# A graph-attention layer with a mixture of experts: four PSUM banks for the edges' sums, one for the first-layer products

## The chip, the cores and the metric

One core of a Trainium2 chip runs the whole kernel. The metric is the device time of one execution in microseconds, as a median over runs. TensorE (PE, with its weight loads as PEld) multiplies into PSUM, a memory of eight banks; VectorE (DVE), ScalarE (ACT) and GpSimd (POOL) work on SBUF and PSUM; SyncE (SP) issues most transfers. Each engine runs its own list of instructions in order, and semaphores tie the lists together.

## The reference

There are 6250 nodes with 256 features and 100000 edges, sorted by destination. The layer is attention over the edges, then a mixture of eight experts, two per node:

```python
h = jnp.einsum('ni,hid->nhd', layernorm(x), W)          # 4 heads of 64
e = leaky(h[src] . a_src + h[dst] . a_dst)              # one score per edge and head
alpha = softmax of e over the edges of each dst
x = x + (segment_sum(alpha * h[src], dst)) @ W_out
t = layernorm(x)
rw, re = top_k(softmax(t @ router_w.T), 2)              # two experts per node
x = x + t + sum over e of combine[:, e] * (gelu(t @ w1[e] + b1[e]) @ w2[e] + b2[e])
```

## The kernel before

**Setup.** The nodes are cut into 50 blocks of 125. A first program normalizes the nodes, writes the table of h with one extra column per head to DRAM, and works out on the chip how the edges fall into 832 tiles of 128 edges, each tile with edges of one block. For each tile it writes small integers to a table `tab_d`: which PSUM bank takes the tile's sum, which bank is to be zeroed (column 5 of `vals`), which bank holds the block before (column 8), and the row of `acc` to which that one goes.

**Edges.** The 832 tiles run in 52 batches of 16. GpSimd gathers the rows of h of a tile's sources into one of three rings. VectorE, TensorE and ScalarE work out the softmax weights of a batch in a chain of small steps, one batch ahead. Then TensorE multiplies each tile's messages by a one-hot matrix into the bank of the tile's block (`aggregate`, L1153); the banks are taken in turn by block number. In every slot ScalarE copies the bank of the block before to its row of `acc` (L1385; to a spare row if the block isn't finished) and writes zeros into the bank that comes next (L1387), both in `evacuate`. TensorE's product of tile t waits for the zeroing of slot t-2, and through it for the product of tile t-3. At the start of a batch VectorE rescales the open bank (`rescale`, L854).

**Experts.** Three blocks make a group; there are 17. From the seventh batch on, a period of 48 slots (three batches, one tile per slot) carries the edges of later blocks and, between them, the experts of one group and the preparation of the next (output projection, residual, normalization, router). Expert e takes six slots. With s the slot of the period, `hidden(g, e+1, f)` (L1180) runs the first-layer products of the next expert for half f in slots 6e and 6e+2, six matmuls each, into one of two banks; ScalarE's `gelu` (L1411) turns the bank into `hT`; `output` (L1226) multiplies by w2 in slots 6e+1, 6e+3 and 6e+4, and VectorE adds the result to `y` (L990). The first expert of the next group has its two first-layer products in slots 42 and 44. The GELUs follow in the product's slot, except where `LATE` moves them behind the exponentials of `weigh`, which need another ScalarE table: slot 26's to 28, slot 42's to 44, slot 44's to 45. In slots 0, 16, 25 and 32 (`FIRST`) the experts' work stands ahead of the edge product, otherwise behind it. From group 12 on the preparation runs six slots later (`behind`); these are called late groups here, the others early ones.

**Banks.** Three for the edges' sums, one (`kbank`) for the small steps, two (`hb0`, `hb1`) for the first-layer products, two (`ob0`, `ob1`) for outputs. The start zeroes the sums' banks with one MEMSET (L1037).

In each slot the order on TensorE is:

```python
if s in FIRST: products(p, s)
if k == 0 and it + 1 < NBAT: d_of_edges(it + 1, 0); d_of_edges(it + 1, 1)   # L1110, waits for VectorE's one-hots (L796)
edges(it, k)                       # a small step of the next batch, then aggregate
if s not in FIRST: products(p, s)
```

Of the kernel before, what the change touches and what calls it, by code (L numbers as in the profile page):

```python
# [22 lines left out]
def gnn_ffn_kernel(nc, x, src, dst, W, attn, W_out, rw, w1, b1, w2, b2, out):  # L23
# [18 lines left out]
    RING = 3  # L42
    AB = 3
    ZW = BT * H
# [25 lines left out]
    with ExitStack() as ctx:  # L70
# [26 lines left out]
        with ExitStack() as st:  # L97
# [93 lines left out]
            with nc.Block() as block:  # L191
# [70 lines left out]
                def _(dve):  # L262
# [127 lines left out]
                    link(v.tensor_scalar(jnext[:, :], jnext[:, :], float(NB - 1), None, ALU.min))  # L390
                    for col, a, more in ((4, jj, 0.0), (5, jnext, 1.0), (8, jj, 2.0)):
                        link(v.tensor_scalar(bmod[:, :], a[:, :], more, None, ALU.add))
                        link(v.tensor_scalar(blkb[:, :], bmod[:, :], 171.0, None, ALU.mult))
                        link(v.tensor_copy(jI[:, :], blkb[:, :]))
                        link(v.tensor_scalar(jI[:, :], jI[:, :], 9, None, ALU.arith_shift_right))
                        link(v.tensor_copy(blkb[:, :], jI[:, :]))
                        link(v.scalar_tensor_tensor(blkb[:, :], blkb[:, :], -3.0, bmod[:, :], ALU.mult, ALU.add))
                        link(v.tensor_scalar(vals[:, :, col], blkb[:, :], 512.0, None, ALU.mult))
# [173 lines left out]
        with ExitStack() as st:  # L572
# [3 lines left out]
            def sem(name):  # L576
# [3 lines left out]
            aggf = agg_ps[:, :, :].rearrange("p b c -> p (b c)")  # L580
            kbank, hb0, hb1, ob0, ob1 = (st.enter_context(nc.psum_tensor(n, [P, 512], F32))
                                                for n in ("kbank", "hb0", "hb1", "ob0", "ob1"))
            hbank = [hb0, hb1]
            eT_ps = kbank[0:ZW, 0:P]
# [100 lines left out]
            with nc.Block() as block:  # L685
# [84 lines left out]
                def _(dve):  # L770
# [78 lines left out]
                    def rescale(b):  # L849
                        dve.wait_ge(S["sc"], b + 1)  # L850
                        dve.wait_ge(S["agg"], BT * b)
                        dve.wait_ge(S["zr"], BT * b - 1)
                        a = first["at"]
                        v.tensor_tensor(a, a, sc[:, :].unsqueeze(2).to_broadcast([P, H, HW]), ALU.mult).then_inc(S["rs"], 1)  # L854
# [234 lines left out]
                def _(pe):  # L1089
# [50 lines left out]
                    def aggregate(b, k):  # L1140
                        t, q = b * BT + k, k // 4
                        if k == 0:
                            if b > 0:
                                pe.wait_ge(S["rs"], b)
                            else:
                                pe.wait_ge(S["oh"], QUADS - 1)
                        elif k == 12:
                            pe.wait_ge(S["oh"], QUADS * b + QUADS + (1 if b + 1 < NBAT else 0))
                        if t == 0:
                            pe.wait_ge(S["am"], 1)  # L1150
                        elif t > 1:
                            pe.wait_ge(S["zr"], t - 1)
                        T.matmul(bank_of[k // 8][k % 8], oh[:, (4 * b + q) % OHQ, k % 4, :], rings[b % RING][:, k, :],  # L1153
                                 start=False, stop=True, skip_group_check=True).then_inc(S["agg"], 1)
# [28 lines left out]
                    def hidden(g, e, f):  # L1183
                        u, w = g % 2, size(g) * Q + size(g) * Q % 2
                        if e == 0 and f == 0:
                            pe.wait_ge(S["init"], 4)
                            pe.wait_ge(S["w1l"], NE)
                            pe.wait_ge(S["ul"], TC(g, len(parts(g)) - 1))
                        if HC(g, e, f) > 2:
                            pe.wait_ge(S["gl"], HC(g, e, f) - 2)  # L1190
                        fs = slice(f * P, (f + 1) * P)
                        exact(hbank[f][:, 0:w], [(w1h[:, e, k, fs], w1l[:, e, k, fs]) for k in range(KC)],
                              [(xTh[:, u, k, 0:w], xTl[:, u, k, 0:w]) for k in range(KC)]).then_inc(S["h1"], 1)
# [131 lines left out]
                    def products(p, s):  # L1325

                        if p is not None and 0 <= p < GROUPS:
                            experts(p, s)
                        if p is not None and p + 1 < GROUPS:
                            if s // 6 == NE - 1 and s % 6 in (0, 2):  # L1330
                                hidden(p + 1, 0, s % 6 // 2)
                            prepare(p + 1, s - behind(p + 1))
# [18 lines left out]
                def _(act):  # L1351
# [42 lines left out]
                    GELUS = [s for s in range(3 * BT) if s % 6 in (0, 2)]  # L1394
                    LATE = {26: 2, 42: 2, 44: 1}

# [9 lines left out]
                    def gelu(g, e, f):  # L1406
                        w = size(g) * Q
                        if HC(g, e, f) == 1:
                            act.wait_ge(ld_ffn, 16 * 3)
                        act.wait_ge(S["h1"], HC(g, e, f))  # L1410
                        A.activation(hT[:, e % 2, f, 0:w], hbank[f][:, 0:w], ACT.Gelu, bias=b1_sb[:, e, f:f + 1]).then_inc(S["gl"], 1)  # L1411

# [89 lines left out]
```

## Time and profile before

| | us |
|---|---|
| median of 3 runs | 1639.95 |
| lowest and highest | 1638.79, 1641.68 |
| the profiled execution | 1641.15 |
| its span | 1638.7 |
| matmuls busy (PE) | 1364.4 |
| VectorE busy | 1106.8 |
| ScalarE busy | 989.5 |
| GpSimd busy | 836.6 |

The profile is one execution. A row of the timeline gives the start in us from the span's start, the length, the engine, the line of the kernel, the operation and, in brackets, the engine's idle time just before it with what ended it. An engine's busy time says little by itself; what counts is which wait ends last in each stretch.

### The profile page before, as it was taken

The page shows a single profiled execution, that of the slowest core. Times are in us where ns is not written, and L with a number is a line of the kernel's source. Part 1 is how long each engine was busy: PE and PEld are TensorE (multiplying, and loading weights), DVE is VectorE, ACT ScalarE, POOL GpSimd, SP SyncE. Part 2 cuts the span into 40 slices and gives each one's busy share as a digit, 9 for nine tenths or more (in the row PEclk, how much of TensorE's full clock was granted, in tenths as well). Part 3 has the DMA queues.
Part 4 walks back from the last instruction along what each step waited for, and adds up shares of the span by engine and source line. Part 5 has one row for each costly group of instructions (what it writes and reads, how often), then busy time and mean ns, then how long its engine had stood idle before and what let it go on. Part 6 is the DMA issues. An engine that isn't in the chain of part 4 may idle for free.

```text
span 1638.7 us, 24809 instructions
## 1 busy us (share of the span) xinstructions
PE 1364.4 (83%) x7177; PEld 1123.4 (69%) x7177; DVE 1106.8 (68%) x3062; ACT 989.5 (60%) x2522; POOL 836.6 (51%) x886
## 2 busy tenths in 40 slices
PE   5741566588999898999898899898899888998998
PEld 3530344367777777777777777777777777777887
DVE  6522465667777776778686777676767777777643
ACT  3530444456666666767666666676666676767733
POOL 1237566655656555565555555555555555552000
PEclk9875566789999999999999999999999999999999
DMA  9354354333433343333333333343333333356000
GB/s 220 96 162 133 102 153 122 105 106 104 116 107 115 106 112 105 114 110 113 103 111 105 107 108 113 105 114 105 113 104 115 106 113 105 116 104 77 1 17 16
DMA packets 89789, 174.52 MB, mean 106 GB/s; under 512 B 22471, under 2 KB 56081, under 8 KB 89625
## 3 DMA queue, kind: packets, MB, share of 16 engines
q0 software_dynamic: 40448, 111.89, 26.1%
q1 hardware_dynamic: 48103, 60.78, 12.5%
q8 instruction: 60, 0.98, 0.2%
q14 instruction: 72, 0.59, 0.1%
q10 hardware_dynamic: 1106, 0.27, 0.1%
HBM read 159.26 MB, written 14.43 MB: 106 GB/s over the span
## 4 chain that ended last, share of the span: by engine, by line
PE 48%; ACT 16%; DVE 11%; another core or an unknown queue 9%; issue 7%; ACTq 2%; DVEq 0%
PE agg_ps L1153 16%; PE ob L1226 14%; PE hb L1180 10%; ACT agg_ps L1387 5%; ACT acc L1385 4%; DVE ring L861 2%; PE ob L1262 2%; ACT hT L1411 2%; ACT L1411 2%; DVE oh L796 2%; ACT L1398 2%; ACTq L662 1%; PE ob L1232 1%; DVE y L990 1%
## 5 line engine op out<-in xcount | busy, mean ns | idle before, releaser
L753 POOL DMA_INDIRECT ring<-table,srcE x832 | 804.6, 967 | 591.7 <-PE agg_ps L1153 284.0
L1153 PE MATMUL agg_ps<-ring,oh 128*128 128x260 f32 x1664 | 545.9, 428 | 44.0 <-ACT agg_ps L1387 30.4
L1385 ACT COPY acc<-agg_ps x831 | 307.1, 370 | 331.8 <-issue 124.1
L1226 PE MATMUL ob<-w_sb,hT 128*125 128x256 f32 x1600 | 416.3, 386 | 24.0 <-DVE y L990 13.0
L1153 PEld LDWEIGHTS agg_ps<-ring,oh 128*128 128x128 f32 x1664 | 309.0, 207 | 101.0 <-ACT agg_ps L1387 42.1
L1226 PEld LDWEIGHTS ob<-w_sb,hT 128*125 128x125 f32 x1600 | 297.6, 190 | 86.6 <-issue 19.2
L1387 ACT COPY agg_ps<-zc 128x260 f32 x832 | 314.6, 378 | 28.6 <-issue 2.3
L861 DVE TENSOR_TENSOR ring<-ring,kbank 128x1024 f32<-128x1024 f32 x208 | 244.6, 1213 | 43.2 <-ACT ring L1403 37.9
L990 DVE SCALAR_TENSOR_TENSOR y<-ob,cmb,y 125x256 f32<-125x256 f32 x400 | 188.9, 475 | 87.8 <-PE ob L1226 47.2
L1411 ACT ACTIVATE hT<-hb,b_sb 128x375 f32<-128x375 f32 (+1 forms) x272 | 153.6, 565 | 115.7 <-PE hb L1180 90.9
L1180 PE MATMUL hb<-xTh,w1l 128*128 128x376 f32 (+1 forms) x544 | 190.0, 431 | 0.0
L796 DVE TENSOR_TENSOR oh<-kbank,relE 128x512 f32<-128x512 f32 x208 | 140.9, 677 | 3.0 <-PE agg_ps L1153 2.2
L1180 PE MATMUL hb<-xTl,w1h 128*128 128x376 f32 (+1 forms) x544 | 139.1, 337 | 0.0
L1180 PE MATMUL hb<-xTh,w1h 128*128 128x376 f32 (+1 forms) x544 | 138.1, 336 | 0.0
L1180 PEld LDWEIGHTS hb<-xTh,w1l 128*128 128x128 f32 x544 | 104.4, 195 | 16.0
L1180 PEld LDWEIGHTS hb<-xTh,w1h 128*128 128x128 f32 x544 | 99.8, 193 | 0.0
L1180 PEld LDWEIGHTS hb<-xTl,w1h 128*128 128x128 f32 x544 | 99.5, 193 | 0.0
L801 DVE TENSOR_REDUCE dsum<-kbank 128x64 f32<-128x192 f32 x52 | 18.6, 357 | 115.5 <-remote 102.6
L759 POOL TENSOR_TENSOR rstd<-mv,root_ 125x3 f32<-125x3 f32 (+1 forms) x17 | 14.8, 869 | 126.0 <-DVE mv L923 125.7
L1118 PE MATMUL kbank<-ident,eC 128*64 128x128 f32 x52 | 15.9, 305 | 72.2 <-issue 41.2
L486 PE MATMUL bank<-wcat,xnT 128*125 128x264 f32 x200 | 58.2, 417 | 16.3 <-ACT xnT L549 10.1
L1110 PE MATMUL kbank<-d,OT 128*128 x832 | 29.3, 170 | 45.2 <-DVE oh L796 27.0
(285 smaller groups left out, 1436.0 us busy)
## 6 DMA issues: line engine op xcount, KB each, us to landing
OT<-relb_d SPq DMA_DIRECT2D x52, 512.0 KB
ring<-table,srcE POOLq DMA_INDIRECT x832
y<-in_x_dram SPq DMA_DIRECT2D x50, 125.0 KB
out_dram<-y SPq DMA_DIRECT2D x50, 125.0 KB
table<-hrow SPq DMA_DIRECT2D x25, 227.5 KB
acc<-in_x_dram SPq DMA_DIRECT2D x2, 1568.0 KB
acc<-in_L_ffn_w_dram SPq DMA_DIRECT2D x1, 2048.0 KB
w_sb<-in_L_ffn_w_dram SPq DMA_DIRECT2D x1, 2048.0 KB
```

The lines of the kernel that those rows point to most:

```text
L486: m = T.matmul(bank[2 + b % 3][0:Q, 0:WIDE], xnT[:, b % 2, k, :], wcat[:, k, :], start=k == 0, stop=k == KC - 1)
L753: pool.indirect_dma_start(out=rings[b % RING][:, k, :], out_offset=None, in_=table[:, :], in_offset=bass.IndirectOffsetOnAxis(ap=srcE[:, t ...
L796: v.tensor_tensor(oh[:, (4 * b + q) % OHQ], iota_ps.unsqueeze(1).to_broadcast([P, 4, P]), relE[:, t0:t0 + 4].unsqueeze(2).to_broadcast([P, ...
L861: v.tensor_tensor(m, m, al.to_broadcast([P, 4, H, DH]), ALU.mult).then_inc(S["msg"], 1)
L990: v.scalar_tensor_tensor(y[0:Q, u, i, :], o[0:Q, 0:D], cmb[0:Q, u, i, e:e + 1], y[0:Q, u, i, :], ALU.mult, ALU.add).then_inc(S["ya"], 1)
L1153: T.matmul(bank_of[k // 8][k % 8], oh[:, (4 * b + q) % OHQ, k % 4, :], rings[b % RING][:, k, :], start=False, stop=True, skip_group_check= ...
L1180: t = T.matmul(out_, a, b_, start=j == 0, stop=j == len(terms) - 1)
L1226: t = T.matmul(o[0:Q, 0:D], hT[:, e % 2, f, cols], w2_sb[:, e, f, :], start=f == 0, stop=f == KC - 1)
L1262: t = T.matmul(ob1[0:Q, j * D:(j + 1) * D], oT[:, j, k, :], wout_sb[:, k, :], start=k == 0, stop=k == KC - 1)
L1385: A.copy(row_of[h][k % 8], closed[h][k % 8]).then_inc(S["ev"], 1)
L1387: A.copy(coming[h][k % 8], zc[:, 0:1].to_broadcast([P, ROW])).then_inc(S["zr"], 1)
L1411: A.activation(hT[:, e % 2, f, 0:w], hbank[f][:, 0:w], ACT.Gelu, bias=b1_sb[:, e, f:f + 1]).then_inc(S["gl"], 1)
```

## The change

The sums take four banks in turn in place of three, and ScalarE zeroes the bank two blocks ahead of the open one. TensorE's product and VectorE's rescaling wait for a zeroing one slot older. The bank number is now a remainder by four, worked out with a shift by two. The first-layer products share one bank, so each waits for the GELU just before it in place of the one before that. The second first-layer product of the next group moves from slot 44 to slot 45, and its GELU from 45 to 46.

```diff
-    AB = 3
+    AB = 4
...
-                    for col, a, more in ((4, jj, 0.0), (5, jnext, 1.0), (8, jj, 2.0)):
+                    for col, a, more in ((4, jj, 0.0), (5, jnext, 2.0), (8, jj, 3.0)):
                         link(v.tensor_scalar(bmod[:, :], a[:, :], more, None, ALU.add))
-                        link(v.tensor_scalar(blkb[:, :], bmod[:, :], 171.0, None, ALU.mult))
-                        link(v.tensor_copy(jI[:, :], blkb[:, :]))
-                        link(v.tensor_scalar(jI[:, :], jI[:, :], 9, None, ALU.arith_shift_right))
+                        link(v.tensor_copy(jI[:, :], bmod[:, :]))
+                        link(v.tensor_scalar(jI[:, :], jI[:, :], 2, None, ALU.arith_shift_right))
                         link(v.tensor_copy(blkb[:, :], jI[:, :]))
-                        link(v.scalar_tensor_tensor(blkb[:, :], blkb[:, :], -3.0, bmod[:, :], ALU.mult, ALU.add))
+                        link(v.scalar_tensor_tensor(blkb[:, :], blkb[:, :], -float(AB), bmod[:, :], ALU.mult, ALU.add))
...
-            kbank, hb0, hb1, ob0, ob1 = (...)
-            hbank = [hb0, hb1]
+            kbank, hb, ob0, ob1 = (...)
...
-                        dve.wait_ge(S["zr"], BT * b - 1)
+                        dve.wait_ge(S["zr"], BT * b - 2)
...
-                        elif t > 1:
-                            pe.wait_ge(S["zr"], t - 1)
+                        elif t > 2:
+                            pe.wait_ge(S["zr"], t - 2)
...
-                        if HC(g, e, f) > 2:
-                            pe.wait_ge(S["gl"], HC(g, e, f) - 2)
+                        if HC(g, e, f) > 1:
+                            pe.wait_ge(S["gl"], HC(g, e, f) - 1)
...
-                            if s // 6 == NE - 1 and s % 6 in (0, 2):
-                                hidden(p + 1, 0, s % 6 // 2)
+                            if s // 6 == NE - 1 and s % 6 in (0, 3):
+                                hidden(p + 1, 0, s % 6 // 3)
...
-                    LATE = {26: 2, 42: 2, 44: 1}
+                    LATE = {26: 2, 42: 2, 44: 2}
```

## Rows read from the trace of the kernel before

**Rows 1.** Stretches: from:to, length, busy us (count) by engine, granted clock, DMA.

```profile
340.00:1563.00 1223.00, 1109.06 (x6030) 931.37 (x6029) 900.85 (x2465) 830.34 (x2074) 673.51 (x697) 0.98 0.38 104
```

**Rows 2.** TensorE's waits, 340 to 1560 us: total, times, longest us.

```profile
PE agg_ps L1153 <- ACT agg_ps L1387: 25.2, 29, 2.7
...
PE kbank L1110 <- DVE oh L796: 15.4, 11, 1.7
PE ob L1226 <- DVE y L990: 13.0, 13, 1.4
PE kbank L1118 <- DVE eC L805: 9.9, 8, 2.1
...
PE agg_ps L1153 <- issue: 6.2, 11, 1.5
...
PE agg_ps L1153 <- DVE agg_ps L854: 3.9, 8, 0.5
```

**Rows 3.** Timeline around slot 19 of an early group, 1029 to 1038 us.

```profile
1029.79 0.38 ACT L1387 COPY agg_ps<-zc 128x260 f32 x1
...
1033.70 0.38 ACT L1387 COPY agg_ps<-zc 128x260 f32 x1
...
1034.13 0.71 PE L1153 MATMUL agg_ps<-ring,oh 128*128 128x260 f32 x2 [0.99 <-ACT agg_ps L1387]
...
1035.06 0.57 ACT L1411 ACTIVATE hT<-hb,b_sb 128x375 f32<-128x375 f32 x1
...
1036.65 0.69 PE L1180 MATMUL hb<-xTh,w1l 128*128 128x376 f32 x2
```

**Rows 4.** Timeline, slot 47's edge product: the first and last of four stalls.

```profile
346.02 0.71 PE L1153 MATMUL agg_ps<-ring,oh 128*128 128x260 f32 x2 [1.52 <-issue]
...
1162.85 1.20 PE L1153 MATMUL agg_ps<-ring,oh 128*128 128x260 f32 x2 [2.04 <-ACT agg_ps L1387]
```

**Rows 5.** The page's row of the edge products, whole span.

```profile
L1153 PE MATMUL agg_ps<-ring,oh 128*128 128x260 f32 x1664 | 545.9, 428 | 44.0 <-ACT agg_ps L1387 30.4
```

**Rows 6.** Timeline, slots 44 to 0 of an early group, 994 to 1003 us.

```profile
994.75 0.60 PE L1153 MATMUL agg_ps<-ring,oh 128*128 128x260 f32 x2
...
996.21 0.60 PE L1153 MATMUL agg_ps<-ring,oh 128*128 128x260 f32 x2
...
997.29 0.57 ACT L1411 ACTIVATE hT<-hb,b_sb 128x375 f32<-128x375 f32 x1
...
997.51 0.60 PE L1153 MATMUL agg_ps<-ring,oh 128*128 128x260 f32 x2
...
1000.97 0.57 ACT L1411 ACTIVATE hT<-hb,b_sb 128x375 f32<-128x375 f32 x1 [2.07 <-PE hb L1180]
...
1002.21 0.56 PE L1110 MATMUL kbank<-d,OT 128*128 x16 [1.52 <-DVE oh L796]
```

**Rows 7.** Timeline, the same slots of a late group, 1402 to 1410 us.

```profile
1402.79 0.60 PE L1153 MATMUL agg_ps<-ring,oh 128*128 128x260 f32 x2
...
1405.59 0.57 ACT L1411 ACTIVATE hT<-hb,b_sb 128x375 f32<-128x375 f32 x1
...
1409.28 0.56 PE L1110 MATMUL kbank<-d,OT 128*128 x16 [0.65 <-DVE oh L796]
```

**Rows 8.** Timeline, slot 32's product and slot 30's GELU, early group.

```profile
1056.43 0.59 PE L1180 MATMUL hb<-xTh,w1l 128*128 128x376 f32 x2
1056.50 0.57 ACT L1411 ACTIVATE hT<-hb,b_sb 128x375 f32<-128x375 f32 x1
```

**Rows 9.** Timeline, slot 14's product and slot 12's GELU, late group.

```profile
1351.06 0.69 PE L1180 MATMUL hb<-xTh,w1l 128*128 128x376 f32 x2
...
1351.39 0.58 ACT L1411 ACTIVATE hT<-hb,b_sb 128x375 f32<-128x375 f32 x1
```

**Rows 10.** Timeline, the start's zeroing of the sums' banks.

```profile
106.53 1.34 DVE L1037 MEMSET agg_ps<- 128x1536 f32 x1 [0.32 <-issue]
```

More of the change, by code:

```diff
@@ L580, in gnn_ffn_kernel @@
             aggf = agg_ps[:, :, :].rearrange("p b c -> p (b c)")
-            kbank, hb0, hb1, ob0, ob1 = (st.enter_context(nc.psum_tensor(n, [P, 512], F32))
-                                                for n in ("kbank", "hb0", "hb1", "ob0", "ob1"))
-            hbank = [hb0, hb1]
+            kbank, hb, ob0, ob1 = (st.enter_context(nc.psum_tensor(n, [P, 512], F32)) for n in ("kbank", "hb", "ob0", "ob1"))
             eT_ps = kbank[0:ZW, 0:P]
@@ L1188, in hidden @@
                             pe.wait_ge(S["ul"], TC(g, len(parts(g)) - 1))
-                        if HC(g, e, f) > 2:
-                            pe.wait_ge(S["gl"], HC(g, e, f) - 2)
+                        if HC(g, e, f) > 1:
+                            pe.wait_ge(S["gl"], HC(g, e, f) - 1)
                         fs = slice(f * P, (f + 1) * P)
-                        exact(hbank[f][:, 0:w], [(w1h[:, e, k, fs], w1l[:, e, k, fs]) for k in range(KC)],
+                        exact(hb[:, 0:w], [(w1h[:, e, k, fs], w1l[:, e, k, fs]) for k in range(KC)],
                               [(xTh[:, u, k, 0:w], xTl[:, u, k, 0:w]) for k in range(KC)]).then_inc(S["h1"], 1)
@@ L1410, in gelu @@
                         act.wait_ge(S["h1"], HC(g, e, f))
-                        A.activation(hT[:, e % 2, f, 0:w], hbank[f][:, 0:w], ACT.Gelu, bias=b1_sb[:, e, f:f + 1]).then_inc(S["gl"], 1)
+                        A.activation(hT[:, e % 2, f, 0:w], hb[:, 0:w], ACT.Gelu, bias=b1_sb[:, e, f:f + 1]).then_inc(S["gl"], 1)
                     def prepare(g, s):
```

## The prediction

> **What bounds the kernel now.** I read the view of stretches first, then the waits of TensorE, then the timeline around each place that the change touches. In the stretch in which edges and experts run together, TensorE's matmuls are busy for 1109 of 1223 us at a granted clock of 0.98, so at the 2.4 GHz level [rows 1]. TensorE is the engine to follow, and its 114 idle us are all that a change in ordering can win there. The view of its waits says what ends them [rows 2]. Three rows belong to the edge product of L1153: 25.2 us until ScalarE's zeroing (L1387), 6.2 us put down to issue, 3.9 us until VectorE's rescaling (L854), which itself waits for a zeroing. Together 35.3 us: the pool that the first half of the change can draw on. No row there is a wait of the first-layer product (L1180) for a GELU: two banks hide it wholly.
>
> **Part one, four banks for the edges' sums.** Nothing is added per tile: ScalarE still copies one bank out and zeroes one. What moves is the wait: the product of tile t waits for the zeroing of slot t-3 and not t-2; the rescaling is relaxed by one slot as well. Slot 19 shows what that is worth [rows 3]. The product began at 1034.13, after 0.99 us idle, because the zeroing begun at 1033.70 had ended at 1034.08. The zeroing one slot earlier ended at 1030.17. With the new wait TensorE would have gone on at once. A stall of this kind goes wholly if it is shorter than the distance between two zeroings; that holds here (0.99 against 3.9 us), and two copies of 0.38 us each [rows 3] keep the distance over 0.7 everywhere. The longest stall is 2.7 [rows 2]; it arises where ScalarE was held up, and that sets the zeroings apart as well. So the pool of 35.3 us is removed in the first instance, and what counts is what is late next.
>
> Some 10.8 us of the pool stand at the end of a period: the 3.9 us of the rescaling, and 6.9 us in slot 47 of four periods, of which the first and the last are shown [rows 4]. They lie in the same knot as the new waits at slot 45 and are settled there. Elsewhere 24.4 us remain as gain. Before the experts start, the page's total of the same wait is 30.4 against 25.2 [rows 5, 2], so 5.2 us more; TensorE is not the bound there, and I take 2 of 0 to 5.2.
>
> **Part two, one bank for the first-layer products.** Every product now waits for the GELU just before it. The two products of an expert's pair stand two slots apart, the next pair four slots on, with edge and output products between; the places where the trace shows the GELU ending too late are these.
>
> *Slot 45 and the period's end, early groups (11 periods).* Before, the last product ran in slot 44. Now it stands in slot 45 behind that slot's edge and output products. From the edge product of slot 44 (994.75) one edge product takes about 0.44, and slot 45's edge plus output take 997.51 - 996.21 = 1.30, so TensorE is ready at 996.49. The GELU it waits for ran from 997.29 to 997.86 [rows 6]. New wait: 1.4 us. Queued behind it on TensorE are the products of slots 46 and 47 and the next period's first one. But 1.52 us of idle time stand right behind, before the small products of L1110 at 1002.21, and they end on VectorE's one-hot (L796), which depends on slot 45's output product, now issued earlier and not later [rows 6]. So most is covered: cost between -0.5 (all covered, the rescaling's wait gone as well) and +1.4; I take 0.3, times 11 = 3.3 us. If that cover were gone it is 15.4. The cover in total is 15.4 us over 11 waits [rows 2].
>
> *The same, late groups (3 periods).* Ready at 1402.79 + 0.44 + 1.30 = 1404.53, the GELU ends at 1406.16: 1.63 us; only 0.65 of idle time behind it [rows 7]. 1.0 each, 3 us; bounds 0.5 and 1.6.
>
> *Slot 32.* Here the product comes ahead of the edges. It began at 1056.43; the GELU of the product before ended at 1057.07 [rows 8]. Wait 0.7 in each of 11 early periods: 7.8 us. Behind it TensorE later waits for VectorE's eC (L1118) 9.9 us in 8 periods [rows 2]; that covers it if the small products' result is not late by the same amount. Between 0 and 7.8; I take 4.4, a little over the middle.
>
> *Slot 14, late groups (4).* Product at 1351.06, GELU's end at 1351.97 [rows 9]: 0.96 with a hand-over of 0.05, 3.8 us in all. Nothing idle follows. Other products of these four periods, priced by the same row, cost at most another 3.8; I take 0.5, since the outputs behind them wait for VectorE anyway (13.0 us over all [rows 2]).
>
> *Slot 20.* After slot 19's wait is gone the next product would start at 1035.66 in place of 1036.65; its GELU ends at 1035.63 [rows 3]. In this period nothing is lost. Where the margin is smaller a part comes back: 0 to 0.99 in each of 11; I take 2 us in all.
>
> *Small things.* The tail's products stand a full output product away from their GELU (0.57 [rows 8]): 0 to 0.2 each of 14, 1 us. The start's MEMSET of three banks took 1.34 [rows 10]; a fourth adds 0.45 at most. The integer form of the bank number drops three small VectorE instructions of the setup, hidden behind the gathers of the edge lists: nothing.
>
> **Sum.** -24.4 - 2 + 3.3 + 3 + 4.4 + 3.8 + 0.5 + 2 + 1.5 = -7.9 us on the profiled execution's 1641.15 us (its span of 1638.7 and 2.45 around it), 1633.3. The median of the runs shown is 1.2 below that execution, so as a median 1632. I give **1633**.
>
> The Trainium skill's page "Perfetto Trace Analysis", section "Matmuls", says that independent matmul groups should rotate through PSUM banks so that one's evacuation overlaps the next one's products. It is for the first half of this change and against the second; taken alone for the second it makes the period's end uncovered, which is the slower rival below. The trace agrees that two banks hide the GELU (no such wait in [rows 2]).
>
> One reading makes all of this less sure. The GELU at 1000.97 had waited 2.07 us for a first-layer product [rows 6], although by the record TensorE had gone from that product to the next edge product at 996.21. What ends a wait can come several us after a matmul's recorded end. The same page, section "Tensor Engine Instruction (MATMUL, LD_WEIGHTS)", says that the recorded end is estimated and that the semaphore is pushed after PSUM's acknowledgement; the row agrees that the two differ, by over 4 us here. If the hand-over of slot 45's product is late in the same way, the next period's first product waits too, which I hold in the slower rival.
>
> **The rivals.**
> 1. *The period's end isn't covered.* The products behind slot 45 on TensorE feed ScalarE and VectorE later, so the idle time at L1110 moves along and isn't filled. Price: 11 x 1.4 + 3 x 1.63 = 20.3 in place of 6.3, net +6, 1647; with a second wait of 0.6 in 14 periods (GELU at 1000.97 plus 0.57, against 1002.21 less a product of about 1.2 us) 1655. For it: TensorE's order is fixed and three engines meet there. Against it: the one-hot that ends the wait doesn't depend on the product that is moved. It decides from 1.0 us per period (14 us over 14).
> 2. *Everything is covered.* Slots 45 and 32 fall into idle time: -24.4 - 2 + 3.8 + 0.5 + 2 + 1.5 = -18.6, 1622.5. For it: 15.4 and 9.9 us of cover [rows 2]. Against it: in slot 32 the cover lies behind a chain that starts at the delayed product.
> 3. *The change doesn't do what it says*: the waits of 25.2 us go, and TensorE waits as long at VectorE's sums (13.0 us at L1226 [rows 2]) or at a GELU. Then within 3 us of 1640. For it: VectorE and ScalarE are fed by TensorE and feed it. Against it: slot 19, where nothing else was late [rows 3].
>
> **How the numbers follow.** Forecast 0.42 (own range 1626 to 1638), rival 1 0.26, rival 2 0.12, rival 3 0.20. 0.2% is 3.3 us, about what a measurement here can tell from no change. Faster: forecast nearly whole and rival 2, 0.52. Same: rival 3 and the forecast's edge, 0.21. Slower: rival 1, with a little of rival 3, 0.27. The range goes from rival 2's time, less a margin, into rival 1: 1620 to 1653.
>
> **What would show it.** The wait of L1153 for L1387 falls from 25.2 to under 5 us; if not, part one is wrong. L1180 gets waits for L1411 in slots 45, 32 and (late) 14, of 1.4, 0.7 and 0.9 us; if there are none, the second half is free and rival 2 holds. The wait of L1110 for L796 falls from 15.4 to near nothing if the cover works; if it stands and the waits at slot 45 stand too, it is rival 1. If L1226's waits for L990 grow by what L1153's lose, it is rival 3. Wrong altogether would be a wait in slot 0 of more than 1 us for the GELU of slot 46.

## Result and the profile after

The changed kernel took 1651.58 us (median of 10 runs, 1643.56 to 1655.59), the kernel before 1634.05 (10 runs, 1626.41 to 1641.68, the three of the first table among them). The ratio is 1.0096, 95% interval 1.0069 to 1.0122: slower by 1%, where 0.4% faster was forecast. Run again on two other chips, each time beside the kernel before, it gave 1.0014 (0.9988 to 1.0041) and 0.9996 (0.9972 to 1.0019). So the change loses 16 us by that ratio on one chip and nothing that can be measured on two; the forecast gain of 8 us came on none. The chips differ too: the kernel before took 1634 and 1636 us on two of the chips used here, or on one chip used twice, and 1614 to 1616 on four others. The changed kernel with all its gathers was run beside it on the first chip and on two of the four.

The profiled execution took 1649.66 us, 8.5 more than before's, so the two traces show only about half of the difference. Functions from the edge products on stand three lines higher than before: L1153 is now L1150, L1180 is L1177, L1387 is L1384, L1411 is L1408, L1226 is L1223, L1110 is L1107. TensorE's waits after (engine, tile, line and what it waited for: us in total, times, longest), for [rows 2]:

```profile
PE hb L1177 <- ACT hT L1408: 21.6, 33, 1.5
PE ob L1223 <- DVE y L987: 18.1, 19, 1.7
PE ob L1229 <- DVE xTl L933: 17.8, 11, 2.2
PE kbank L1124 <- DVE oh L793: 15.4, 14, 2.1
PE hb L1177 <- issue: 15.0, 13, 1.4
```

The page's rows of the edge products and the first-layer products (busy, mean ns | idle before and what ended most of it), the first for [rows 5]:

```profile
L1150 PE MATMUL agg_ps<-ring,oh 128*128 128x260 f32 x1664 | 533.9, 422 | 4.3 <-issue 2.4
...
L1177 PE MATMUL hb<-xTh,w1l 128*128 128x376 f32 (+1 forms) x544 | 183.1, 418 | 36.6 <-ACT hT L1408 21.6
```

The edge products' 44.0 us of idle time are 4.3: part one took away just what it was to take away. The first-layer products went from 0 to 36.6, and the outputs' wait for VectorE's sums grew from 13.0 to 18.1 and the wait at L1124 from 5.0 to 15.4. The 15.4 us before the small products (now L1107) are no row here any more. TensorE is idle for 128 us of the stretch and not for 114 [rows 1]:

```profile
340.00:1563.00 1223.00, 1094.55 (x5976) 911.99 (x5974) 891.73 (x2445) 822.22 (x2050) 675.43 (x695) 0.98 0.38 104
```

Where in the period that happened is worked out from the records: us from one edge product's first weight load to the next one's, mean over the 11 early periods. The last two columns are the two kernels without gathers, an experiment below.

```
slots        before   after      before, no gathers   changed, no gathers
1 to 5         9.04    8.87            8.01                 7.22
18, 19         4.64    4.19            3.64                 3.64
31 to 38      17.44   18.82           13.66                13.58
44 to 47       8.92    8.70            6.15                 7.71
all 48        81.66   82.89           72.36                73.51
```

So an early period lost 1.23 us (13.5 in 11), the four full late ones gained 0.56 each, the warm-up gained 3.1, the tail lost 1.0: together the span's 9.1. The period's end gained 0.2; the loss stands at slots 31 to 38. All other slots together took 55.30 us a period before and 55.37 after. The timeline there, TensorE and then ScalarE, for [rows 8] (start, us, [idle before <- what ended it]):

```profile
1057.44 0.65 PE L1229 MATMUL ob<-ident,xn 125*128 125x125 f32 x4
...
1058.18 0.69 PE L1177 MATMUL hb<-xTh,w1l 128*128 128x376 f32 x2
...
1063.10 0.43 PE L1229 MATMUL ob<-ident,xn 125*128 125x125 f32 x2 [1.08 <-DVE xTl L933]
1063.98 0.61 PE L1177 MATMUL hb<-xTh,w1l 128*128 128x376 f32 x2 [0.45 <-ACT hT L1408]
```

```profile
1061.75 0.58 ACT L1422 CAST xTh<-ob 128x500 fp32r<-128x500 f32 x1 [3.11 <-remote]
1062.63 0.38 ACT L1382 COPY acc<-agg_ps  x1 [0.30 <-issue]
1063.04 0.38 ACT L1384 COPY agg_ps<-zc 128x260 f32 x1
1063.36 0.57 ACT L1408 ACTIVATE hT<-hb,b_sb 128x375 f32<-128x375 f32 x1
```

Slot 29's transposes (L1229) ended at 1058.09, but ScalarE's cast of them, which waits for nothing else, begins at 1061.75, after 3.11 us of idle time: the word of the end, a semaphore, came 3.66 us late. By the trace's record that semaphore was raised 3.63 to 3.75 us after the transposes in all 11 early periods, and 0.01 us after them in all 11 of before and of the changed kernel without gathers, an experiment below. TensorE itself had gone on to the products at 1058.18. Slot 30's copy, zeroing and GELU queue behind that cast, and slot 32's product, which begins at 1063.98, waits for the GELU. In before it ran without a wait [rows 8].

The period's end, TensorE and then ScalarE, for [rows 6]:

```profile
1002.48 1.03 PE L1223 MATMUL ob<-w_sb,hT 128*125 128x256 f32 x4
1004.77 0.61 PE L1177 MATMUL hb<-xTh,w1l 128*128 128x376 f32 x2 [1.27 <-issue]
...
1008.50 0.62 PE L1177 MATMUL hb<-xTh,w1l 128*128 128x376 f32 x2 [0.69 <-ACT hT L1408]
...
1009.64 0.56 PE L1107 MATMUL kbank<-d,OT 128*128 x16
```

```profile
1002.85 1.28 ACT L1408 ACT_TABLE_LOAD   x1
1004.14 0.57 ACT L1408 ACTIVATE hT<-hb,b_sb 128x375 f32<-128x375 f32 x1
```

The new wait at slot 45 is there, 1.27 us (1.4 forecast), behind the load of GELU's table, and the 1.5 us that TensorE used to wait ahead of the small products paid for it.

### The profile page after: what moved, and what is told of

It reads as the page before. It is cut to its first block, busy times and chain, and to the rows that moved or that the text cites. A ratio compares the mean times of both kernels' runs of the same rounds, so it can differ in the third digit from the quotient of the medians.

```text
span 1647.9 us, 24806 instructions
## 1 busy us (share of the span) xinstructions
PE 1358.9 (82%) x7177; PEld 1112.2 (67%) x7177; DVE 1102.7 (67%) x3059; ACT 989.2 (60%) x2522; POOL 841.3 (51%) x886
## 4 chain that ended last, share of the span: by engine, by line
PE 40%; ACT 23%; DVE 12%; another core or an unknown queue 9%; issue 7%; ACTq 3%; DVEq 0%; DMA 0%; SPq 0%
PE agg_ps L1150 13%; PE ob L1223 11%; PE hb L1177 8%; ACT agg_ps L1384 6%; ACT acc L1382 6%; ACT hT L1408 3%; ACT L1408 3%; PE ob L1259 2%; ACT L1395 2%; DVE oh L793 2%; DVE ring L858 2%; ACTq L659 1%; ACTq L664 1%; DVE y L987 1%
## 5 line engine op out<-in xcount | busy, mean ns | idle before, releaser
L1150 PE MATMUL agg_ps<-ring,oh 128*128 128x260 f32 x1664 | 533.9, 422 | 4.3 <-issue 2.4
L1223 PE MATMUL ob<-w_sb,hT 128*125 128x256 f32 x1600 | 415.1, 385 | 37.2 <-DVE y L987 18.1
L1223 PEld LDWEIGHTS ob<-w_sb,hT 128*125 128x125 f32 x1600 | 296.9, 189 | 101.8 <-issue 22.3
L1150 PEld LDWEIGHTS agg_ps<-ring,oh 128*128 128x128 f32 x1664 | 310.1, 207 | 45.3 <-ACT agg_ps L1384 5.2
L1384 ACT COPY agg_ps<-zc 128x260 f32 x832 | 314.7, 378 | 28.6 <-issue 2.3
L1408 ACT ACTIVATE hT<-hb,b_sb 128x375 f32<-128x375 f32 (+1 forms) x272 | 153.8, 566 | 102.2 <-PE hb L1177 66.1
L1177 PE MATMUL hb<-xTh,w1l 128*128 128x376 f32 (+1 forms) x544 | 183.1, 418 | 36.6 <-ACT hT L1408 21.6
L1177 PEld LDWEIGHTS hb<-xTh,w1l 128*128 128x128 f32 x544 | 98.3, 191 | 68.9 <-ACT hT L1408 34.4
L1177 PE MATMUL hb<-xTl,w1h 128*128 128x376 f32 (+1 forms) x544 | 138.3, 336 | 0.0
L1177 PE MATMUL hb<-xTh,w1h 128*128 128x376 f32 (+1 forms) x544 | 138.1, 336 | 0.0
L1177 PEld LDWEIGHTS hb<-xTh,w1h 128*128 128x128 f32 x544 | 99.5, 192 | 0.1
L1177 PEld LDWEIGHTS hb<-xTl,w1h 128*128 128x128 f32 x544 | 98.3, 191 | 0.0
L1408 ACT ACT_TABLE_LOAD x50 | 64.2, 1283 | 0.9
```

What stands on the lines that cost most here:

```text
L1177: t = T.matmul(out_, a, b_, start=j == 0, stop=j == len(terms) - 1)
L1223: t = T.matmul(o[0:Q, 0:D], hT[:, e % 2, f, cols], w2_sb[:, e, f, :], start=f == 0, stop=f == KC - 1)
L1384: A.copy(coming[h][k % 8], zc[:, 0:1].to_broadcast([P, ROW])).then_inc(S["zr"], 1)
L1408: A.activation(hT[:, e % 2, f, 0:w], hb[:, 0:w], ACT.Gelu, bias=b1_sb[:, e, f:f + 1]).then_inc(S["gl"], 1)
```

## Experiments

All ratios are to the kernel before, measured beside it on the same chip, with 95% intervals.

**Part two alone.**

```diff
-    AB = 4
+    AB = 3
...
-                            pe.wait_ge(S["zr"], t - 2)
+                            pe.wait_ge(S["zr"], t - 1)
```

> Part two without part one: three banks for the edges' sums as before, one bank for the first-layer products, the last one in slot 45. The prediction's account: the four banks are worth 26 us (24.4 + 2), so without them the time is the changed kernel's 1651.6 plus 26, about 1677, ratio 1.026. My theory now: in the steady stretch the four banks' gain was handed on to other waits on ScalarE and VectorE, and only the warm-up's 4 us and a little more were kept; then 1655 to 1662, ratio 1.013 to 1.017, and the edge product's wait for ScalarE's zeroing is back at 20 us or more. Rival, that the single bank costs nothing by itself and the four banks do: 1.000 to 1.004.

Measured: 1.0120 (1.0098 to 1.0142), 19.4 us more than before; the forecast's terms of part two add up to 18.5. Against the changed kernel's 1.0014 and 0.9996 on other chips that gives part one 17 to 20 us: less than the 26 of the prediction, more than the few us I then thought. The edge products' waits came back, but at 6.8 us for the zeroing and 10.3 put down to issue, and not at 20 for the zeroing; the trace is of the fastest of the six runs. Part one alone wasn't tried: four banks of sums and two for the first layer make nine, one more than the eight in use.

**Slot 44 kept.**

```diff
-                            if s // 6 == NE - 1 and s % 6 in (0, 3):
-                                hidden(p + 1, 0, s % 6 // 3)
+                            if s // 6 == NE - 1 and s % 6 in (0, 2):
+                                hidden(p + 1, 0, s % 6 // 2)
```

> The changed kernel with the last first-layer product of a period back in slot 44 (the GELU behind it one slot later, as before). If the loss is the wait at the end of a period (the prediction's first rival: 1.4 us in 11 periods and 1.6 in 3, uncovered), the product in slot 44 waits at least as long, with less before it, so the time changes by more than 5 us, to either side. My theory now: the end of the period is covered (0.2 us gained there per period by the records), so the place of this one product is worth under 4 us: ratio 1.008 to 1.012.

Measured: 1.0129 (1.0107 to 1.0152), on the chip of one_bank_alone. Against the changed kernel's later 1.0014 and 0.9996 the move to slot 45 is worth 1.2 to 1.3%, more than I expected: with one bank the product seems better behind the edge and output products of slot 45. This is across chips, so the size is loose.

**Slot 32's experts behind the edge products**, in the changed kernel and, as a control, in before.

```diff
-                    FIRST = (0, 16, 25, 32)
+                    FIRST = (0, 16, 25)
```

> The changed kernel with slot 32's experts behind that slot's edge products and not ahead of them. My theory now: slots 31 to 38 lose 1.4 us in each of 11 early periods because the product of slot 32 waits there for the GELU of slot 30 with everything behind it; with the edge product ahead the wait is filled, so 8 to 15 us less than the changed kernel: ratio 1.000 to 1.005. Rival: the loss comes from ScalarE and VectorE being late all over the period, and the wait moves on to the next place; then within 3 us of the changed kernel, 1.008 to 1.012.

> The control: the kernel before with slot 32's experts behind that slot's edge products. There the product does not wait for a GELU, so the order should be worth nothing: ratio 0.998 to 1.002. If the ordering by itself gains 5 us or more (0.997 or less), what the changed kernel gains by it is not the wait's price.

> The changed kernel with slot 32's experts behind the edge products, a second time. The first gave 0.993 and the changed kernel itself 1.0014 and 0.9996 on two other chips. If the order of slot 32 is what the single bank needs, it is 0.990 to 0.997 here too; if that run was favoured by its chip, 0.998 to 1.002.

Measured: 0.9930 (0.9911 to 0.9948) and, on another chip, 0.9979 (0.9963 to 0.9995); the control 1.0019 (0.9997 to 1.0041). The first is below the 1.000 to 1.005 expected. With one line the changed kernel beats before, and the same line gains before nothing. The product of slot 32 now stands behind an edge product instead of ahead of one, and in both traces its wait for the GELU is gone from the early periods. Against the changed kernel elsewhere it is worth 0.2 to 0.8%, 3 to 13 us; the second run fell into neither of the two bands expected of it.

**Part two with slot 32's experts behind.**

> Part two alone (three banks for the edges' sums) with slot 32's experts behind the edge products. With that order the four-bank kernel took 0.993 and before_32_behind 1.002. The prediction's account of part one (26 us, 1.6%) gives 1.007 to 1.011 here. My theory now: part one was worth only 0.2 to 0.3% while the product of slot 32 waited ahead of the edge products, since what it gained earlier was lost there; with the wait filled it is worth its 20 to 26 us, so 1.005 to 1.011. Rival, that the gain of product_32_behind comes from the order with one bank alone and part one is worth nothing in it either: 0.992 to 0.997.

Measured: 1.0097 (1.0068 to 1.0126). With this order the four banks are worth 1.2 to 1.7% (0.9979 and 0.9930 elsewhere), 19 to 27 us.

**The changed kernel again.**

> The changed kernel itself, beside the runs that follow. Expected: the ratio measured first, 1.007 to 1.012. If it is more than 0.5% away from 1.0096, ratios do not carry from one chip to another and only kernels run side by side are compared.

> The changed kernel itself once more, beside the one above. Two chips gave 1.0096 and 1.0014, so anything from 1.000 to 1.011 is expected; what counts is the difference to slots_40_42.

Measured: 1.0014 and 0.9996, as in the result. The first ratio doesn't carry over. In the first trace the cast began 3.65 to 3.77 us behind slot 29's transposes in all 11 early periods; in the profile of changed_again 0.28 to 3.57, and its slot 31 took 5.36 us and not 6.73, 15 us over 11 periods. The profile of changed_beside lies between, 1.99 to 3.59 and 6.12 us; it is of that kernel's slowest run there, 1630.84 us. In before's first trace the delay was 3.63 to 3.68 in ten and 2.95 in one, so late words alone don't tell the two kernels apart.

**Slot 30's GELU ahead of the edge bank's copy and zeroing.**

```diff
+                            sooner = p is not None and s0 + k == 30 and 0 <= p < GROUPS
+                            if sooner:
+                                gelu(p, 6, 0)
                             if 0 <= it < NBAT:
                                 evacuate(it, k)
...
-                                    if e < NE and 0 <= p < GROUPS:
+                                    if e < NE and 0 <= p < GROUPS and not sooner:
```

> The changed kernel with one thing moved on ScalarE: in slot 30 the GELU comes ahead of the copy and the zeroing of an edge bank (0.37 + 0.38 us) and not behind them. My theory: the product of slot 32 begins 0.8 us sooner in each of 11 early periods and in some late ones, so 6 to 12 us less than the changed kernel, ratio 1.002 to 1.006. If what holds slot 32 up is not the GELU but the late word of TensorE's products (the same for both orders), within 3 us: 1.008 to 1.012.

> The same with slot 32's experts behind the edge products. My theory: the wait is filled already and the GELU is no longer what ends last there, so within 4 us of product_32_behind, ratio 0.991 to 0.995. If it is 0.988 or less, the GELU still ends last at slot 32 with the edge product ahead.

Measured: 0.9979 (0.9958 to 1.0000), 0.35% under changed_again beside it, and 0.9947 (0.9921 to 0.9974) with the experts behind. So the GELU is what slot 32 waits for, and its place in ScalarE's queue is worth 5.7 us. With the experts behind as well it is 3.8 us less again; the order alone gave 0.9930 and 0.9979 on other chips, so both cures seem to fill much the same gap, but they weren't compared on one chip.

**No gathers after the third batch**, before and changed, then part two alone. This leaves work out: every later batch uses the rows that lie in its ring already, and VectorE waits for the ring's earlier products and not for gathers.

```diff
-                            if it + RING < NBAT:
+                            if it < 0:
                                 gathers(it + RING, q)
...
-                        dve.wait_ge(gathered[b % RING], 16 * BT * (b // RING + 1))
+                        dve.wait_ge(gathered[b % RING], 16 * BT)
+                        if b >= RING:
+                            dve.wait_ge(S["agg"], BT * (b - RING) + BT)
```

> The kernel before with work left out: GpSimd gathers the first three batches only, and every later batch uses the rows that lie in the ring already. My theory: the late words of TensorE's ends (3.6 us after the transposes of slot 29 in every early period of the trace of before) come from the trains of gathers; without them the word comes within 0.1 us, slot 31 falls from 5.6 to under 3 us, and the kernel takes 0.93 to 0.97. If the words stay late, something else holds them and the time stays within 1%.

> The changed kernel with the same work left out. My theory: what made the changed kernel lose is the single bank's GELU waiting for late words; without them its loss at slots 30 to 33 is gone and it is 0.3 to 1.5% faster than before_no_gathers of this same call. Rival: the chain product, GELU, product in one bank costs as much by itself; then it is as slow as before_no_gathers or slower.

> Part two alone (three banks for the edges' sums), with the same work left out as before: only the first three batches are gathered. Before took 1474.2 us this way and the changed kernel 1489.2. By the prediction's account the four banks are worth 26 us, so this takes about 1515. By the records of those two runs the slots without a first-layer wait got 1.1 us shorter in 11 periods and 1.2 in 4, so my theory gives part one 15 to 19 us: 1504 to 1508, and part two 30 to 34 us. If part one is worth under 5 us: 1489 to 1494.

Measured: 1474.18, 1489.17 and 1495.69 us (ratios 0.9014, 0.9104, 0.9253, the third from another chip). GpSimd's gathers, with their transfers, cost the kernel 10%, though GpSimd was busy for half the span. Without them the granted clock is 1.00 in the stretch below and the changed kernel still loses 15.0 us. The stretch 320 to 1400 us of before and of the changed kernel (columns as in [rows 1]):

```profile
320.00:1400.00 1080.00, 1054.13 (x5953) 903.89 (x5952) 880.10 (x2438) 815.00 (x2041) 12.73 (x15) 1.00 0.10 33
```

```profile
320.00:1400.00 1080.00, 1043.42 (x5885) 891.74 (x5884) 874.27 (x2409) 805.50 (x2017) 12.74 (x15) 1.00 0.10 33
```

TensorE's waits in that stretch, before and changed (the edge products are L1155, the first-layer products L1179):

```profile
PE agg_ps L1155 <- ACT agg_ps L1389: 8.1, 21, 0.7
PE ob L1228 <- DVE y L992: 6.5, 14, 0.5
```

```profile
PE hb L1179 <- ACT hT L1410: 20.0, 22, 1.6
PE ob L1225 <- DVE y L989: 10.0, 26, 0.6
```

Two things follow. Of the 25.2 us for which the edge products waited for zeroings, 8.1 are left when no gather runs: with three banks still there, two thirds of the wait need the gathers too. And the loss has moved. The table above puts slots 31 to 38 at nothing and slots 44 to 47 at +1.56 us a period, 17 us. The timeline shows it whole, TensorE and ScalarE:

```profile
745.75 1.03 PE L1225 MATMUL ob<-w_sb,hT 128*125 128x256 f32 x4
748.03 0.61 PE L1179 MATMUL hb<-xTh,w1l 128*128 128x376 f32 x2 [1.26 <-ACT hT L1410]
```

```profile
746.11 1.28 ACT L1410 ACT_TABLE_LOAD   x1
747.40 0.57 ACT L1410 ACTIVATE hT<-hb,b_sb 128x375 f32<-128x375 f32 x1
```

About the same wait as with gathers, and nothing idle behind to pay for it. My theory of late words as the only loss fell here. Part one is worth 6.5 us in this setting (8.3 by the spans of the two traces), part two costs 21.5, both across chips; the 15 to 19 us that I expected of part one were too much.

The 1.28 us between Exp and GELU are in the Trainium skill too: "ScalarE activation tables: per-element evaluation and per-set limits", section "What a function is on this engine", puts two functions of different sets one table load (1283 ns) apart; the trace agrees (1.28 us).

**The next group's products in slots 40 and 42**, with the first GELU ahead of the switch to Exp; without gathers and with them.

```diff
-                            if s // 6 == NE - 1 and s % 6 in (0, 3):
-                                hidden(p + 1, 0, s % 6 // 3)
+                            if s in (40, 42):
+                                hidden(p + 1, 0, (s - 40) // 2)
...
-                    LATE = {26: 2, 42: 2, 44: 2}
+                    LATE = {26: 2, 42: -2, 44: 0}
```

> The changed kernel with the same work left out, and the next group's two first-layer products in slots 40 and 42 in place of 42 and 45; the GELU of the first comes in slot 40, ahead of ScalarE's switch to the table of Exp, and not in slot 44 behind the switch back. My theory: the 1.5 us per early period and some less per late one that slots 44 to 47 cost are the wait for that GELU, so 14 to 20 us go: 1469 to 1476, as fast as before_no_gathers or faster. Rival, that the single bank makes one of the later products wait as long wherever these two stand: 1484 to 1492.

> The changed kernel with the two products in slots 40 and 42, with all gathers. My theory: the wait at slot 45 goes, but here late words made TensorE wait behind it anyway in most periods, so a third to all of the 16 us come back: 3 to 16 us less than the changed kernel beside it (0.2 to 1.0%). If the period's end is fully covered, as the first profile of the changed kernel had it (0.2 us gained per period), within 3 us of it.

Measured: 1504.72 us without gathers, 15.6 more than changed_no_gathers on another chip, and 1.0075 (1.0043 to 1.0107) with them beside changed_beside's 0.9996. Both expectations failed. The wait for the GELU fell from 20.0 to 3.8 us, and TensorE stopped one slot later. Its waits without gathers, then slot 46 on TensorE and on VectorE:

```profile
PE ob L1225 <- DVE y L989: 25.6, 40, 1.2
PE kbank L1109 <- DVE oh L793: 9.0, 14, 1.3
```

```profile
751.59 1.13 PE L1225 MATMUL ob<-w_sb,hT 128*125 128x256 f32 x4 [1.17 <-DVE y L989]
```

```profile
748.78 2.35 DVE L860 TENSOR_TENSOR ring<-ring,kbank 128x1024 f32<-128x1024 f32 x2 [2.47 <-ACT ring L1402]
751.05 0.48 DVE L989 SCALAR_TENSOR_TENSOR y<-ob,cmb,y 125x256 f32<-125x256 f32 x1
751.45 2.35 DVE L860 TENSOR_TENSOR ring<-ring,kbank 128x1024 f32<-128x1024 f32 x2
```

VectorE runs four messages of 1.2 us there, and the sum that frees an output bank stands between them. They start when ScalarE's Exp is through, which the GELU in slot 40 holds up: in one period compared, Exp begins 10.18 us after the edge product of slot 38 and not 7.83. Products taken out of slots 44 and 45 only bring TensorE to that wait sooner.

**The gathers ahead of the power**, without and with slot 32's experts behind.

```diff
+                            if it + RING < NBAT:
+                                gathers(it + RING, q)
                             if p is not None and p + 1 < GROUPS and s0 == BT and q == (3 if behind(p + 1) else 1):
                                 deviations(p + 1)
-                            if it + RING < NBAT:
-                                gathers(it + RING, q)
```

> The changed kernel with one thing moved on GpSimd: the four gathers of slot 23 come ahead of the power for the standard deviation and not behind it. So two trains of four gathers with a gap between them stand where eight ran back to back, ahead of the transposes of slot 29. My theory: the word of these transposes, late by 0.3 and 0.7 us in the two periods whose train had a gap and by 2.1 to 3.6 us in the others, comes within 1 us in most periods, slot 31 falls by 1 to 2 us in 11 periods, and the ratio is 1 to 1.5% below the changed kernel's on the same chip (1.001 there): 0.986 to 0.994. If the length of the train doesn't matter: within 0.3% of the changed kernel.

> The same with slot 32's experts behind the edge products too. My theory: both gains add up in part, 0.983 to 0.991 and the fastest so far. If the two fill the same gap, as fast as the better one of the two alone.

Measured: 1.0006 (0.9983 to 1.0029) and 0.9961 (0.9942 to 0.9979), both slower than expected. That holds against the changed kernel's 1.0014 and 0.9996; on this chip, where before took 1636 us, the changed kernel wasn't run, and against the first result's 1.0096 the move would be worth 0.9%. The late word went wholly, in 11 of 11 periods. TensorE's transposes, ScalarE's cast and GpSimd's gathers around them:

```profile
639.17 0.65 PE L1229 MATMUL ob<-ident,xn 125*128 125x125 f32 x4 [0.92 <-DVE y L987]
```

```profile
639.86 0.58 ACT L1422 CAST xTh<-ob 128x500 fp32r<-128x500 f32 x1 [1.11 <-PE ob L1229]
```

```profile
633.42 0.89 POOL L756 TENSOR_TENSOR rstd<-mv,root_ 125x3 f32<-125x3 f32 x1
635.16 1.13 POOL L750 DMA_INDIRECT ring<-table,srcE  x1 [0.85 <-PE agg_ps L1150]
```

The cast begins 0.04 us behind the transposes and slot 31 takes 3.15 us and not 6.73, but a good part is lost again: slots 28 and 29 are 1.7 us longer than in the first profile after, and the waits for VectorE's sums rose to 27.5 us. An early period takes 81.42 us, against 82.89 in the first profile after and 81.66 in before's.

**Each gather released by its own tile**, with slot 32's experts behind.

```diff
-                        if b >= RING:
-                            pool.wait_ge(S["agg"], BT * (b - RING) + 4 * q + 4)
                         for k in range(4 * q, 4 * q + 4):
                             t = b * BT + k
+                            if b >= RING:
+                                pool.wait_ge(S["agg"], BT * (b - RING) + k + 1)
...
-                    FIRST = (0, 16, 25, 32)
+                    FIRST = (0, 16, 25)
```

> The same, and each gather waits for the end of its own tile's product and not for that of the last tile of four. The gathers no longer come in trains of four and eight. My theory: words that come late behind the trains come sooner; without any gather the kernel before is 10% faster, so breaking the trains is worth 0.5 to 3%: 0.965 to 0.990. Rival: TensorE passes four tiles in about the time of four gathers, the trains form by themselves, and it is within 0.3% of product_32_again.

Measured: 1.0061 (1.0036 to 1.0085), 0.8% over product_32_again beside it. Worse than the rival: in one period ten gathers now ran in a row, 0.30 us between them, and the longest waits of the trace stand behind such trains:

```profile
PE agg_ps L1150 <- DVE agg_ps L851: 34.6, 12, 3.8
```

## Why the prediction was wrong

**The step that failed** is the one after the pool: "Elsewhere 24.4 us remain as gain." The waits of L1153 went, as foreseen (25.2 to no row), but the time didn't come with them. The slots outside 31 to 38 and 44 to 47, with the pool's waits at slots 6 and 19 among them, took as long after as before (55.37 and 55.30 us a period). Slot 18's stretch, which ends with the wait of slot 19's edge product, gained 0.98 us, and the next gave 0.53 back. Slot 5's gained 0.45, and slot 6's gave 0.42 back.

The pool was read as the price of three banks, but 17 of the 25.2 us go when the gathers go, with the three banks still there. Slot 19, the prediction's own example [rows 3], is one of these; TensorE and then ScalarE in before:

```profile
1029.99 1.12 PE L1153 MATMUL agg_ps<-ring,oh 128*128 128x260 f32 x4
...
1033.30 0.38 ACT L1385 COPY acc<-agg_ps  x1 [3.12 <-PE agg_ps L1153]
```

The copy ahead of the zeroing waited for slot 16's product, the first of that row, which by the record had ended 2.62 us earlier. Without gathers slot 19 has no such wait. A late word holds up ScalarE and VectorE alike (VectorE's sum at 1060.29 us of the trace after began 3.36 us behind slot 28's output). So when the zeroing is no longer what TensorE waits for, another step behind a late word is. That is the mechanism of the third rival. "Slot 19, where nothing else was late" spoke against it and was misread. The sign named for that rival came only in part: L1226's wait for VectorE's sums grew by 5.1 us, and the small product's at L1124 by 10.4. The prediction had seen a word come over 4 us behind the record, but let it bear on slot 45 alone.

Measured, part one is worth 6.5 us without gathers and 17 to 27 with them on other chips, where 26 were forecast; the 6 to 9 us that it lacks against the changed kernel's two later runs are about the whole of the 8 us that were forecast and not found. On the first chip it wasn't measured by itself; if part two costs there what it costs elsewhere, 4 us of part one are left.

**Slot 32** was mis-sized: 4.4 us, bounds 0 to 7.8. In the first trace slots 31 to 38 lost 1.37 us in each of 11 periods, 15 us; the order of that slot is worth 3 to 13 us on other chips, and without gathers the product doesn't wait at all. The wait itself is somewhat less than the 7.8 us forecast for 11 periods, 5.0, and slot 31 took 0.7 us more than before's 5.6 in the periods at full clock. The cover was misread: of the 9.9 us at the small product for eC only 3.6 stood behind slot 32 in the early periods. They were spent, but at L1124, behind slot 38, TensorE waited 10.4 us for VectorE where it had waited 4.9. And in 9 of the 11 periods the idle time at slot 32 was followed by a spell at the lower clock (last section).

**The period's end** came out inside its bounds: -0.2 us a period, 0.3 forecast, with the wait at slot 45 of 1.27 for 1.4, and the 15.4 us before the small products spent. What I missed is where the cover came from. Without gathers it is gone, and the end costs 1.56 us, about the price of the first rival. So that rival's time was met by the first measurement, and its mechanism only by an experiment. The sign named for "wrong altogether" wasn't there: slot 0 waited 0.69 us, not over 1.

**Other terms.** At slot 20 the prediction allowed 2 us for a first-layer product that waits for its GELU. No such wait came there; the 0.53 us a period (5.8 in 11) that went back stand one slot earlier, where the output projection (L1259) waits 2.8 us in all for ScalarE's copy `oT`. Slots 11 to 14 of the late periods lost 0.37 each, less than the 0.96 of slot 14 alone, as slot 11 gained 0.81. The warm-up gave 3.1, not 2. Part two as a whole, 18.5 forecast (16 without the 2 us of slot 20 and the 0.5 of the fourth bank's MEMSET, which come only with part one), measured 19.4 with gathers and 21.5 without. That the sum is near is luck, as its terms stood in other places.

**What stays open** is why the first chip lost 16 us and two others nothing. Its late words were at their longest in nearly every period and slot 31 explains 15 us between the first and the second trace of the changed kernel. But before had the same late words there, whether any other run shared that first chip isn't known, and the words were not shortened there.

## What to carry to other kernels

An idle row tells what ended a wait, not what caused it: before a pool of idle time is booked as gain, look at when the engine named there learned of its own input, and if the word was late, expect the same wait under another name. When a double buffer is given up, keep other work between producer and consumer (one line of order, an edge product ahead of slot 32's experts, took the changed kernel from no gain to 0.2 to 0.7% below before, on other chips). Taking the cause away for once, here the gathers, separates in two runs what a long profile mixes.

## What the runs showed of the hardware

The word that the transposes had ended reached ScalarE 3.66 us behind their recorded end when eight gathers had run back to back on GpSimd (0.95 us each, 1.25 apart), and 0.04 us behind it when the power and a wait of 0.85 us split them. Delays in between were 0.3 to 0.7, 2.1, 2.8 and 3.5 us. Without gathers the semaphore was raised 0.01 us behind the end in every early period, and the kernel before was 9.9% faster. What path the words and the gathers share wasn't found.

TensorE's clock was at 2.4 GHz in the stretch but for spells of 3.4 us, two of them 6.8, at 1.2 GHz, each behind idle time of TensorE. One of the changed kernel, in slot 32 (columns as in [rows 1]):

```profile
980.00:990.00 10.00, 9.34 (x57) 7.90 (x58) 5.14 (x14) 6.16 (x17) 4.32 (x6) 0.83 0.37 109
```

Read in windows of 0.5 us, before had 51 us of such spells between 340 and 1600 us, spread over slots 0 to 2, 6, 32, 36, 37 and 47; the changed kernel 38 us, after 400 us all in slot 32. The clock thus did not make the changed kernel slower overall. At slot 32 it added to the waits: the early periods had 18.8 us at 1.2 GHz in slots 31 to 34, against 10.2 in slots 31 to 37 of before.
